# A graph-attention layer on one core: the turn between two passes, with the sums of two passes taken out in an earlier group and VectorE's additions ahead of an AND

### What is the reference?

```python
h_prime = (x @ weight.T).reshape(n, heads, f_out)
alpha_src = jnp.sum(h_prime * att_src, axis=-1)
alpha_dst = jnp.sum(h_prime * att_dst, axis=-1)
C = alpha_src[None, :, :] + alpha_dst[:, None, :]
tau = adj_t * jnp.exp(jnp.maximum(0.2 * C, C))
att_weights = tau / jnp.sum(tau, axis=1, keepdims=True)
z = jnp.einsum('mnh,nhf->mhf', adj_t * att_weights, h_prime)
out = _layernorm(x + z.reshape(n, heads * f_out) + bias)
```

### What does the change do?

`turn_group` is 2 for the fourth pass (k = 3) and 3 for the last (k = 13), where it was 4 for both. In all passes VectorE's additions move from `finish_step`, which runs after the XOR and the AND of the step, to the place right after the step's compare, ahead of that XOR and AND.

```diff
     def turn_group(k):
-        return {1: 1, 2: 2}.get(k, 4)
+        return {1: 1, 2: 2, 3: 2, LAST: 3}.get(k, 4)
...
+            def add_all_halves(k):
+                for n in range(len(pairs(k))):
+                    add_halves(k, n).then_inc(bank_free, 1)
+
             def finish_step(k, g):
                 nb = blocks_of(k)
                 c = chunk(k)
                 js = slice(0, nb)
-                if g == turn_group(k + 1):
-                    for n in range(len(pairs(k))):
-                        add_halves(k, n).then_inc(bank_free, 1)
...
             for i in range(EARLY, NG * NPS):
                 k, g = i // NG, i % NG
                 compare(k, g)
+                if k and g == turn_group(k):
+                    add_all_halves(k - 1)
                 for r in range(NPE, NP):
                     if PARTS[r][0] == i:
                         low_parts(r)
...
                 xor_adj(i - 2)
                 and_adj(i - 1)
                 if k:
                     finish_step(k - 1, g)
```

### Where does the old version spend its time?

One profiled execution on the slowest core, in us unless ns is written; L12 is line 12 of the kernel. 1 busy time (PEld: TensorE's weight loads), 2 busy tenths in 40 slices (PEclk: granted clock), 3 DMA queues, 4 the chain that ended last, 5 costly groups with the idle time before them and its releaser, 6 DMA issues.

```text
span 1430.4 us, 59092 instructions
## 1 busy us (share of the span) xinstructions
PE 1362.0 (95%) x27550; PEld 1352.9 (95%) x27550; DVE 1363.3 (95%) x1700; ACT 1367.6 (96%) x1240; POOL 137.8 (10%) x136
## 2 busy tenths in 40 slices
PE   6878999989999999999999999999999999999896
PEld 5877999989999999999999999999999999999896
DVE  6999989999999999999999999999999999899996
ACT  4899999999999999999999999999999999999994
POOL 1100101100101000102000102000002000011000
PEclk9899999999999999999999999999999999999998
DMA  9995999357789368899267898277887176694200
GB/s 195 178 205 136 158 145 139 85 129 68 69 114 131 83 138 78 69 127 133 80 131 69 102 100 129 71 139 72 107 113 122 50 134 62 82 137 108 58 3 16
DMA packets 91069, 152.50 MB, mean 107 GB/s; under 512 B 3772, under 2 KB 78152, under 8 KB 90824
## 3 DMA queue, kind: packets, MB, share of 16 engines
q0 software_dynamic: 59136, 67.12, 53.0%
q1 hardware_dynamic: 31376, 80.75, 16.2%
q10 hardware_dynamic: 312, 0.86, 0.2%
HBM read 332.73 MB, written 17.31 MB: 245 GB/s over the span
## 4 chain that ended last, share of the span: by engine, by line
PE 47%; ACT 47%; DVE 3%; issue 1%; DMA 1%; SPq 0%; POOLq 0%; DVEq 0%; POOL 0%; ACTq 0%
ACT masks_raw L451 45%; PE psum L860 30%; PE psum L864 11%; PE psum L869 6%; DVE masks_raw L649 1%; ACT vals L428 1%; DVE masks_raw L523 1%; DMA drow<-first_dst_scores_dram 0%; ACT stage L459 0%; DMA first_dst_scores_dram<-drow 0%; DMA vals<-in_xT_dram 0%; PE psum L829 0%; DVE flat L607 0%; DVE x_res L712 0%; DVE stage L671 0%
## 5 line engine op out<-in xcount | busy, mean ns | idle before, releaser
L860 PE MATMUL psum<-vals,masks_raw 128*128 128x132 f16 (+1 forms) x16384 | 1337.9, 213 | 48.5 <-DVE masks_raw L649 29.3
L451 ACT ACTIVATE masks_raw<-drow,s_steep 128x1280 fp8e4<-128x1280 f32 (+2 forms) x1139 | 1327.9, 1261 | 30.0 <-DMA drow<-first_dst_scores_dram 17.5
L860 PEld LDWEIGHTS psum<-vals,masks_raw 128*128 128x128 fp8e4 x16384 | 1181.5, 96 | 55.7 <-DVE masks_raw L649 35.9
L864 PE MATMUL psum<-vals,adj 128*128 128x132 f16 x5376 | 961.9, 221 | 1.1 <-issue 0.9
L649 DVE TENSOR_TENSOR masks_raw<-masks_raw,adj 128x2560 uint16<-128x2560 uint16 (+2 forms) x448 | 612.9, 1368 | 22.0 <-issue 21.8
L523 DVE TENSOR_SCALAR masks_raw<-drow,s_neg 128x1280 fp8e4<-128x1280 f32 (+2 forms) x653 | 523.5, 828 | 20.2 <-PE psum L869 15.5
L864 PEld LDWEIGHTS psum<-vals,adj 128*128 128x128 fp8e4 x5376 | 517.9, 96 | 0.7 <-issue 0.7
L869 PE MATMUL psum<-vals,flat 128*128 128x66 f16 x3712 | 234.7, 192 | 1.3 <-issue 1.3
L869 PEld LDWEIGHTS psum<-vals,flat 128*128 128x128 fp8e4 x3712 | 225.3, 96 | 1.6 <-issue 1.6
L387 POOL DMA_DIRECT2D adj<-in_adj_dram x112 | 92.6, 829 | 1154.9 <-PE psum L869 899.7
L869 PE MATMUL psum<-vals,adj 128*128 128x66 f16 x1920 | 190.3, 192 | 0.0
(11 more groups left out here) (63 smaller groups left out, 140.8 us busy)
## 6 DMA issues: line engine op xcount, KB each, us to landing
adj<-in_adj_dram POOLq DMA_DIRECT2D x80, 640.0 KB, 10.9
vals<-vals_dram SPq DMA_DIRECT2D x48, 792.0 KB, 4.9
drow<-dst_scores_dram SPq DMA_DIRECT2D x10, 1280.0 KB, 10.8
vals_dram<-vals SPq DMA_DIRECT2D x16, 792.0 KB, 7.0
adj<-in_adj_dram POOLq DMA_DIRECT2D x16, 512.0 KB, 9.0
adj<-in_adj_dram POOLq DMA_DIRECT2D x16, 384.0 KB, 25.3
vals<-in_xT_dram SPq DMA_DIRECT2D x8, 512.0 KB, 7.2
x_res<-in_x_dram SPq DMA_DIRECT2D x5, 640.0 KB, 11.3
```

Of the source, the lines that this page charges most:

```text
L451: last = nc.scalar.activation(masks[:, i % RING, h, t, 0:width(k)], d[:, h], ACT.Sigmoid, scale=STEEP, bias=s_steep[:, n, hh:hh + 1], satu ...
L860: nc.tensor.matmul(psum[:, bank, o:o + w], masks[:, i % RING, h, t, js], vals[:, n, h, 0:w], start=n == 0 and o == 0, stop=False, skip_gro ...
L864: return nc.tensor.matmul(o, adj8[:, n, js], vals[:, n, :, VA:VT], start=False, stop=n == NT - 1, skip_group_check=True)
```

### What were the times without the change?

| | |
|---|---|
| time, median of 3 runs (lowest to highest) | 1434.93 us (1433.92 to 1440.11) |
| the profiled execution's own time | 1432.15 us |
| its span in the profile | 1430.4 us |
| TensorE matmul busy | 1362.0 us, 95% of the span |
| ScalarE busy | 1367.6 us, 96% |
| VectorE busy | 1363.3 us, 95% |
| GpSimd busy | 137.8 us, 10% |
| mean granted TensorE clock | 0.988 of full speed |

### What was predicted before the run?

TensorE cannot run further ahead than ScalarE, about as full, can follow. Gains of 3 us (fourth pass), 3 us (last) and 1 us (order), less about 1 us for VectorE's idling: 6 us, to 1429 us; 8 in 10 between 1423.5 and 1435.

### Faster or slower?

The kernel now needs 0.71% less time.

The kernel after takes 1426.4 us, median of 5 runs (1424.1 to 1427.6); the kernel before took 1436.44 us in the 5 runs beside it (1433.92 to 1440.11). The ratio is 0.9929, 95% interval 0.9909 to 0.9949: 10.2 us faster, between 7.3 and 13.1.

A forecast was written before the change was run, and what follows sets the result against it.

The forecast's parts named there:

- 1 us lost to VectorE's idling: At the boundaries, VectorE waits for the copies with an AND and an XOR still to do: about 1 us off the gain.
- 3 us for the last: Start of the last pass: TensorE waits 4.6 us, copies come about 3.2 us sooner, 3 us counted as gain.
- 10.8 us of short waits: ScalarE's compares wait for TensorE only 10.8 us in 25 short waits, taken as sign that ScalarE is about as full.
- 3 us for the fourth pass: Into the fourth pass: TensorE idles 6.47 us, copies come 6.3 us sooner, but only 3 us counted as gain.
- 1.5 us wait for the second group: Fourth pass, group 1: TensorE waits an estimated 1.5 us because VectorE still has an AND and an XOR to do.
- The new order by itself is worth little: VectorE's additions ahead of XOR and AND: 0.3 us at the sixth pass, times four such boundaries, 1 us.
- the rival at 1446 us: VectorE idles some 1.4 us at twelve boundaries, its later ANDs delay TensorE: 17 us against 6 us; chance of slower 0.07.

### Why was the prediction right in direction and range, and too small?

The forecast was 1429 us, 6 us faster, from 3 us in the last pass, 3 us in the fourth, 1 us from the order at four other boundaries, and 1 us lost to VectorE's idling. The measured gain is 10.2 us (7.3 to 13.1), inside the stated range.

**The cause of the gain.** TensorE used to stand still at two boundaries until ScalarE had reached its copies and VectorE its additions: 6.47 us into the fourth pass and 4.64 us into the last, and after the second it ran at half clock. These waits are now 0.16 and 0.61 us, though a wait of 3.37 us appeared into the fifth pass. The last pass is the larger part: with the earlier turn and the new order in the last pass alone the kernel was 4.9 us faster (2.4 to 7.3), and from the copies ahead of the last pass but one to those behind the last its trace took 6.7 us less, as with the whole change. Everything else alone was worth 3.3 us (1.9 to 4.7). The two make 8.2 us, within the interval of the whole. The granted clock of the timed runs rose as well, from 0.986 in the mean of 54 runs of the kernel before to 0.990 in the five after; how much of the gain outside the last pass is clock is not separated.

**"3 us for the last": mis-sized, the main error.** The forecast put the wait at 4.6 us and the copies at 3.2 us sooner, and counted 3 because ScalarE is about as full as TensorE. The copies did come 3.1 us sooner (84.46 us behind those of the pass ahead, not 87.57). Two things were wrong.
- The clock was not counted. Behind the 4.6 us wait the granted clock was 0.50 while the new pass was already running. The windows of the profile would have shown it before the change; the busy share does not. With TensorE kept busy by extra products through the wait, the clock stayed at 1.00 and the stretch over the last two passes took 2.7 us less though the last began no earlier. So the sum is 4.64 less 0.61, 4.0 us of idling, and 2.7 us of half clock: 6.7, which is what the stretch lost. In two other traces with the same wait the half clock ended sooner and cost 1.7 and 2.2 us by an estimate from the granted clock, so 5.7 to 6.7 us is a fairer figure for this boundary than 6.7 alone.
- ScalarE did not hold TensorE back there. After its last mask it waited 7.87 us for the final sums before the change and still 3.21 us after it. The room lay at the end of the kernel, in a wait for sums, not in the 10.8 us of short waits that the forecast used as its measure.

**"3 us for the fourth pass": right.** The turn alone gave 3.9 us (2.2 to 5.6). TensorE's wait of 6.47 us fell to 0.21, but 2.97 us came back at the next boundary: ScalarE's copies came 5.9 us sooner at the fourth pass and only 2.0 us sooner at the fifth, because the same compares lie between. That was the forecast's reason. What it left out is that the half clock moved on too: with the whole change the granted clock over the first 10 us of the fourth pass rose from 0.86 to 1.00 and that of the fifth fell from 1.00 to 0.83, so nothing was gained there. The forecast's 1.5 us wait for the second group was 1.06 us with the whole change.

**"The new order by itself is worth little": wrong in the last pass, open elsewhere.** The forecast looked at the sixth pass and found 0.3 us, and there the additions did come 0.3 us sooner behind the copies. It overlooked that the earlier turn of the last pass falls into a step that has an XOR besides the AND. With the turn alone the additions stood behind 2.4 us of XOR and AND, TensorE still waited 2.85 us, the clock still fell, and the stretch of the last two passes was only 2.9 us shorter. The order brings the other 3.8 us. The order alone, with the old turns, gave 3.3 us (1.7 to 4.7); 0.9 of it is seen at the last boundary, the rest was not located. On top of the fourth pass's turn it showed nothing outside the last pass: 3.3 us (1.9 to 4.7) with both, 3.9 us (2.2 to 5.6) with the turn alone.

**"1 us lost to VectorE's idling": about right; the rival at 1446 us, the same loss in every pass: did not happen.** Into the second pass VectorE waits for the copies with an AND still to do, and TensorE's waits there are 1.1 us longer in sum, 4.47 instead of 3.36. Beside the 1.06 us in the fourth pass no further cost of that size shows: VectorE waits longer for the copies, 20.3 us in all instead of 8.8, but the idle time ahead of its ANDs fell from 21.8 to 9.6 us, and its compares wait 13.8 us for TensorE instead of 18.8. Most of the idling moved from one place to another, and the sum of these waits fell from 49.4 to 43.7 us.

### What carries over to other kernels?

A wait of the matmul engine can cost more than its length: here 4.6 us of idling were followed by 1.7 to 2.9 us lost to the clock. So read the granted clock in windows around each long wait, because a busy column of 4.00 looks the same at half clock. A wait removed in the middle of this kernel was in large part handed on, 4.1 of 6.3 us, since another engine is as full; the one removed at the end was kept, as nothing follows. So look at each engine's last wait before giving it as a limit. When a step is moved to another place in a loop, list what that place executes: here an XOR and an AND ahead of the additions decided whether the earlier turn was worth 2.9 or 6.7 us in the trace.

### What did the runs show of the hardware?

The granted clock fell behind waits much shorter than 4.6 us. In the kernel with the earlier turn and the new order in the last pass alone, TensorE waited 1.82 us into the eighth pass and 2.13 us into the tenth, and the windows there read:

```profile
729.00:733.00 4.00, 3.93 (x42) 0.60 0.92 305
...
941.00:945.00 4.00, 3.83 (x41) 0.57 0.99 328
```

Behind waits of 2.15 and 1.81 us at the same two boundaries, in the kernel with the extra products, it stayed at full speed. Behind a wait of 3.37 us into the fifth pass it fell with the whole change (0.83 over the next 10 us) and stayed at 1.00 in the kernel with all but the last pass's part. So the length of a wait did not settle here whether the clock fell.

That is one source of the spread, and not the only one. The eight runs of the kernel with the change in the last pass alone lay between 1426.23 and 1436.42 us. From the copies of the sixth pass to those of the last pass but one, with no change of turn group in between, the traces of the eight kernels took between 730.05 and 736.02 us, and the longest had no half clock in it. A single profile of this kernel is therefore good for single boundaries and not for differences of 3 us in the span.
